# Two of eight source tiles looked up by matrix products in the plain aggregations of a graph network

**Trace summary.** The page is one execution under the profiler, slowest core; times in us unless marked ns, Lnnn a source line. Parts: engine busy times, 40 slices in busy tenths (PEclk is TensorE's granted clock), DMA queues, the critical chain, the costliest instruction groups (busy, mean ns, idle before and its releaser), DMA issues. The chain is left out here.

```text
span 11181.3 us, 197857 instructions
## 1 busy us (share of the span) xinstructions
PE 6637.9 (59%) x51651; PEld 4971.7 (44%) x51651; DVE 6457.7 (58%) x16266; ACT 2228.7 (20%) x6203; POOL 7463.6 (67%) x7880
## 2 busy tenths in 40 slices
PE   1677774333499995633333555586555487555488
PEld 1677773222344443422222333475333376333377
DVE  9899995333399996733323333784333685333586
ACT  0111110000022221000001222342222242222243
POOL 0677775777566661077765777696777696777597
PEclk9755555565555556866656777897777798777798
DMA  0110101000133231000002333002333101333200
GB/s 6 10 11 10 11 10 43 12 12 12 26 72 74 72 72 60 0 13 13 13 11 76 88 88 87 25 26 51 89 88 88 38 26 37 89 89 87 53 26 22
DMA packets 844773, 485.45 MB, mean 43 GB/s; under 512 B 600231, under 2 KB 790113, under 8 KB 843712
## 3 DMA queue, kind: packets, MB, share of 16 engines
q1 hardware_dynamic: 654178, 394.71, 12.8%
q0 software_dynamic: 183392, 90.24, 5.7%
q10 hardware_dynamic: 7166, 0.08, 0.2%
HBM read 417.07 MB, written 66.42 MB: 43 GB/s over the span
## 5 line engine op out<-in xcount | busy, mean ns | idle before, releaser
L1246 POOL DMA_INDIRECT xs<-node_table,idx x2448 | 2367.6, 967 | 1070.7 <-issue 778.7
L1013 POOL DMA_INDIRECT xs<-node_table,idx x1632 | 1643.3, 1007 | 1099.2 <-ACT idx L999 592.9
L1029 PE MATMUL acc<-hot,xs 128*32 128x128 f32 x4896 | 976.0, 380 | 1665.1 <-DMA xs<-node_table,idx 1500.3
L1308 DVE SCALAR_TENSOR_TENSOR act_z<-z,act_z 128x1024 f32<-128x1024 f32 x612 | 720.8, 1219 | 1708.2 <-ACT act_z L1274 1708.2
L1539 POOL TENSOR_TENSOR peak<-alpha,xs_again 128x256 f32<-128x256 f32 x2142 | 1521.4, 748 | 219.6 <-ACT alpha L1560 213.5
L1029 PEld LDWEIGHTS acc<-hot,xs 128*32 128x32 f32 x4896 | 726.3, 156 | 1915.2 <-issue 1587.5
L1604 PE MATMUL acc<-peak 128*128 128x128 f32 x9792 | 1337.5, 288 | 195.7 <-DVE sums L1626 186.8
L1353 PE MATMUL xt<-ident,xs 128*32 128x128 f32 x4896 | 532.0, 386 | 1550.1 <-DMA xs<-node_table,idx 1354.6
L1046 DVE TENSOR_TENSOR sums<-sums,acc 32x128 f32 x2448 | 662.0, 275 | 1317.7 <-PE acc L1029 1276.0
L1604 PEld LDWEIGHTS acc<-peak 128*128 128x128 f32 x9792 | 1202.4, 192 | 326.5 <-DVE sums L1626 280.7
L523 POOL DMA_INDIRECT records_by_destination<-recd_in,row_in x800 | 1071.7, 1340 | 367.7 <-issue 229.4
(11 more groups left out here) (240 smaller groups left out, 9949.3 us busy)
## 6 DMA issues: line engine op xcount, KB each, us to landing
locb<-loc_rows SPq DMA_DIRECT2D x306, 512.0 KB
xs<-node_table,idx POOLq DMA_INDIRECT x4080, 2.4
m_locb<-loc_rows SPq DMA_DIRECT2D x102, 512.0 KB
xwin<-node_table SPq DMA_DIRECT2D x2448, 16.0 KB
gathered<-xs SPq DMA_DIRECT2D x306, 128.0 KB
xs_again<-gathered SPq DMA_DIRECT2D x306, 128.0 KB, 2.1
c_sent_in<-messages_by_source SPq DMA_DIRECT2D x4, 3366.0 KB, 22.0
m_xwin<-node_table SPq DMA_DIRECT2D x816, 16.0 KB
```

The costliest lines, as they stand in the source:

```text
L1013: pool.indirect_dma_start(out=xs[:, h, D * u:D * u + D], out_offset=None, in_=htab, in_offset=bass.IndirectOffsetOnAxis(ap=idx[:, h, u:u + ...
L1029: last = pe.matmul(acc[0:D, u // 4, P * (u % 4):P * (u % 4) + P], xs[:, h, D * u:D * u + D], hot[:, h, u, :], start=True, stop=True)
L1246: pool.indirect_dma_start(out=xs[:, h, D * u:D * u + D], out_offset=None, in_=htab, in_offset=bass.IndirectOffsetOnAxis(ap=idx[:, h, u:u + ...
```

**Starting point.**

| | before |
|---|---|
| median of three runs | 11171.75 us |
| profiled execution, its own time | 11183.07 us |
| its span | 11181.3 us |
| PE / DVE / ACT / POOL busy | 59% / 58% / 20% / 67% of the span |
| TensorE's mean granted clock | 0.698 of 2.4 GHz |
| gathers of the two plain stages | 1632, from 1877.6 to 5845.6 us |

**Computes.**

```python
h = jnp.maximum(_layernorm(x, axis=-1), 0.0)
...
msgs = h[src]
agg = jax.ops.segment_sum(msgs, dst, num_segments=N_NODES)      # stage 0 (scaled by degrees, then @ W + b)
...
msgs = x[src]
out = jax.ops.segment_sum(msgs, dst, num_segments=num_nodes)    # stage 2
...
```

**Change tried.** Of the eight tiles of a half in stages 0 and 2, six are still gathered. The other two (256 edges) are looked up on the chip. The 3125 nodes lie as 125 lanes x 25 blocks of 32 features, node = 25 x lane + block. Per half: SyncE loads the lane and the block of each of the 256 source nodes, broadcast to all partitions; VectorE makes a lane one-hot (125x256, bf16); TensorE multiplies the whole node table, split into three bf16 pieces that sum to the f32 value, by it, 7 groups of 128 rows x 3 pieces = 21 products of 256 columns; VectorE keeps in each group only the rows of the right block (7 operations of up to 128x256 out of PSUM); TensorE folds these to 32x256 with 7 f32 products of 256 columns; ScalarE copies that out; TensorE turns it back to two tiles of 128x32, and ScalarE copies these beside the six gathered ones. The find and the fold are done one round ahead. The sorting part gains a transposed table of lanes and blocks in DRAM, and the node update writes the three pieces. Stage 1's aggregation keeps its old form under a new name.

```diff
+FAR = 2
+NEAR = HALF - FAR
+GROUPS = 7
+PAIRS = 4
...
+                    link(dve, dve.tensor_scalar(src_i[:, :], src_all[:, :], 5243.0, None, ALU.mult))
+                    link(dve, dve.tensor_scalar(src_i[:, :], src_i[:, :], 17, None, ALU.arith_shift_right))
+                    link(dve, dve.tensor_copy(src_parts[:, 0, :], src_i[:, :]))
+                    link(dve, dve.scalar_tensor_tensor(src_parts[:, 1, :], src_parts[:, 0, :], float(-NT5), src_all[:, :],
+                                                       ALU.mult, ALU.add))
+                    dve.sem_inc(keys_ready, 1)
+
+                    for q in range(STRIPS):
+                        strip = slice(D * q, D * q + D)
+                        link(dve, dve.tensor_copy(fold[strip, :], ident[strip, strip]))
+                        link(dve, dve.tensor_scalar(block_of[strip, :], iota[strip, 0:GROUPS], float(STRIPS), float(q),
+                                                    ALU.mult, ALU.add))
                     dve.wait_ge(act_done.sem, 2)
...
+                    if stage != 0:
+                        left = h_sb
+                        for q in range(3):
+                            got = pieces[:, q, :].rearrange("p (t d) -> p t d", d=D)
+                            link(dve, dve.tensor_copy(got, left[:, :, :]))
+                            if q < 2:
+                                link(dve, dve.tensor_tensor(tmp[:, :, :], left[:, :, :], got, ALU.subtract))
...
+                xs = sb(st, f"xs{stage}", [P, 2, HALF * D])
+                idx = sb(st, f"idx{stage}", [P, 2, NEAR], I32)
+                hot = sb(st, f"hot{stage}", [P, 2, HALF, P])
+                srcb = sb(st, f"srcb{stage}", [P, 2, 2, wide], F16)
+                lane_hot = sb(st, f"lane_hot{stage}", [NP5, 2, wide], BF16)
+                masked = sb(st, f"masked{stage}", [P, GROUPS, wide])
+                turned = sb(st, f"turned{stage}", [D, wide])
+                acc = ps(st, f"acc{stage}", [P, 2, 512])
+                found = ps(st, f"found{stage}", [P, PAIRS, 512])
+                folded = ps(st, f"folded{stage}", [D, 512])
...
+                    def load(j, h):
+                        for k in range(2):
+                            sp.dma_start(srcb[:, h, k, :],
+                                         src_rows[k, bass.ds(j * CHUNKS + (h * HALF + NEAR), FAR), :].rearrange(
+                                             "(o t) e -> o (t e)", o=1).to_broadcast([P, wide])
+                                         ).then_inc(src_loaded[h], 16)
+
+                    for h in range(2):
+                        load(0, h)
+                    with sp.Fori(0, last) as j:
+                        for h in range(2):
+                            sp.wait_ge(masked_ready, 2 * PAIRS * j + PAIRS * (h + 1))
+                            load(j + 1, h)
+
...
+                            for u in range(NEAR):
+                                pool.indirect_dma_start(
+                                    out=xs[:, h, D * u:D * u + D], out_offset=None, in_=htab,
+                                    in_offset=bass.IndirectOffsetOnAxis(ap=idx[:, h, u:u + 1], axis=0)
+                                ).then_inc(gathered[h], 16)
...
+                    def indices(j, h):
+                        act.wait_ge(part_ready, 16 * j + (8 * h + 8))
+                        act.activation(idx[:, h, :], src_all[:, bass.ds(j * CHUNKS + h * HALF, NEAR)], ACT.Copy
+                                       ).then_inc(idx_ready, 1)
+
+                    def folded_out(j, h):
+                        act.wait_ge(folded_ready, 2 * j + (h + 1))
+                        act.activation(turned[:, :], folded[:, 0:wide], ACT.Copy).then_inc(turned_ready, 1)
+
+                    def far_rows_out(j, h):
+                        act.wait_ge(rows_ready, 2 * j + (h + 1))
+                        act.wait_ge(part_ready, 16 * j + (8 * h + 8))
+                        act.activation(xs[:, h, D * NEAR:D * HALF], rows[:, 0:D * FAR], ACT.Copy
+                                       ).then_inc(rows_out, 1)
+
+                    def half(j, h):
+                        far_rows_out(*next_half(j, h))
+                        indices(j + 1, h)
+                        folded_out(j + 1, h)
+
...
+                    def find(j, h):
+                        pe.wait_ge(lanes_ready, 2 * j + (h + 1))
+                        for g in range(GROUPS):
+                            cols = slice(P * g, P * g + parts_of(g))
+                            at = wide * (g % 2)
+                            for q in range(3):
+                                done = pe.matmul(found[0:parts_of(g), g // 2, at:at + wide], pieces[:, q, cols],
+                                                 lane_hot[:, h, :], start=(q == 0), stop=(q == 2))
+                            if g % 2 or g == GROUPS - 1:
+                                done.then_inc(found_ready, 1)
+
+                    def fold_blocks(j, h):
+                        for g in range(GROUPS):
+                            if g in (0, 2, 4):
+                                pairs = PAIRS if g == 4 else g // 2 + 1
+                                pe.wait_ge(masked_ready, 2 * PAIRS * j + (PAIRS * h + pairs))
+                            done = pe.matmul(folded[:, 0:wide], fold[0:parts_of(g), :], masked[0:parts_of(g), g, :],
+                                             start=(g == 0), stop=(g == GROUPS - 1))
+                        done.then_inc(folded_ready, 1)
+
+                    def turn_back(j, h):
+                        pe.wait_ge(turned_ready, 2 * j + (h + 1))
+                        pe.wait_ge(rows_out, 2 * j + h)
+                        for v in range(FAR):
+                            done = pe.matmul(rows[:, D * v:D * v + D], turned[:, P * v:P * v + P], ident[0:D, 0:D],
+                                             start=True, stop=True)
+                        done.then_inc(rows_ready, 1)
+
+                    def sweep(j, h):
+                        pe.wait_ge(hot_ready, 2 * j + (h + 1))
+                        pe.wait_ge(rows_out, 2 * j + (h + 1))
+                        pe.wait_ge(gathered[h], 16 * NEAR * j + 16 * NEAR)
+                        for u in range(HALF):
+                            tile = j * CHUNKS + (h * HALF + u)
+                            if u % 4 == 0:
+                                pe.wait_ge(part_added, tile + 4)
+                            done = pe.matmul(acc[0:D, u // 4, P * (u % 4):P * (u % 4) + P],
+                                             xs[:, h, D * u:D * u + D], hot[:, h, u, :], start=True, stop=True)
+                            if u % 4 == 3:
+                                done.then_inc(part_ready, 4)
+
+                    def half(j, h):
+                        find(j + 1, h)
+                        turn_back(*next_half(j, h))
+                        sweep(j, h)
+                        fold_blocks(j + 1, h)
+
...
+                    def lanes_of(j, h):
+                        dve.wait_ge(src_loaded[h], 32 * j + 32)
+                        dve.tensor_scalar(lane_hot[:, h, :], srcb[0:NP5, h, 0, :], lanes[0:NP5, 0:1], None, ALU.is_equal
+                                          ).then_inc(lanes_ready, 1)
+
+                    def mask(j, h):
+                        for g in range(GROUPS):
+                            at = wide * (g % 2)
+                            if g % 2 == 0:
+                                dve.wait_ge(found_ready, 2 * PAIRS * j + (PAIRS * h + g // 2 + 1))
+                            done = dve.scalar_tensor_tensor(
+                                masked[0:parts_of(g), g, :], srcb[0:parts_of(g), h, 1, :], block_of[0:parts_of(g), g:g + 1],
+                                found[0:parts_of(g), g // 2, at:at + wide], ALU.is_equal, ALU.mult)
+                            if g % 2 or g == GROUPS - 1:
+                                done.then_inc(masked_ready, 1)
+
+                    def half(j, h, ahead, second, third):
+                        bases = window_starts(dve, base_i, j, h)
+                        if second:
+                            mask(j + 1, h)
+                        if ahead:
+                            windows_of(*next_half(j, h))
+                        for u in range(HALF):
+                            add(j, h, u, bases[u])
+                        if third:
+                            lanes_of(*next_half(j + 1, h))
+
...
-                aggregate(stage, src_all, local, base_i)
+                gather_and_aggregate(stage)
```

More of the change, by code:

```diff
@@ L96, in build @@
     loc_rows = scratch("loc_rows", [896, P])
+    src_rows = scratch("src_rows", [2, SLOTS, P], F16)
     xs_dram = scratch("gathered", [P, TILES * D])
@@ L112, in build @@
         base_i = sb(top, "base_i", [1, TILES], I32)
+        block_of = sb(top, "block_of", [P, GROUPS])
+        fold = sb(top, "fold", [P, D])
         loads = Count(sem("constant_loads"))
@@ L547, in build @@
```

(140 more changed lines are left out.)

**After the run.** The edit saved 4.3% of the run time.

The changed kernel takes 10687.61 us (median of four runs, 10684.43 to 10693.89) against 11171.49 us; the ratio is 0.9569, with a 95% interval of 0.9558 to 0.9581.

What follows compares the result with a forecast made beforehand. GpSimd's gathers bound stages 0 and 2; with TensorE deciding at 9.2 us a half, 1.4 x 204 = 285 us are won and about 55 given back: 10,940 us predicted, range 10,800 to 11,300 us.

Steps and rivals of the forecast that it cites:

- What bounds the kernel, and the most that can be won: Stages 0 and 2: GpSimd's gathers bound the kernel, 1.33 us each; at most some 2.6 us a half can be won.
- the high clock: Stages 0 and 2: nearly continuous products over 125 to 128 rows bring TensorE full clock, 8.6 us a half.
- the rival of half clock: Stages 0 and 2: clock stays half though TensorE is busy; 15 us a half, near 12,100 us; slower given 0.23.
- The cost of a TensorE step: Stages 0 and 2: at full clock a matmul instruction of 256 array columns steps in 0.134 us.
- The allowance for imperfect meshing: Stages 0 and 2: find, mask, sweep and adds mesh imperfectly, so 9.2 us a half is taken over TensorE's 8.6.
- The set-up and the filling of the pipeline: Splitting the table, new transposes and stores, and filling the pipeline give back about 55 us.
- 8.0 us for six gathers: Stages 0 and 2: GpSimd's six remaining gathers take about 8.0 us a half, against 10.7 for eight.

**Why the forecast was right in direction and too small.**

**The main cause of the outcome.** In the two plain stages GpSimd's issue of gathers set the pace, and the change took two of eight away: a half of eight tiles went from 10.69 to 8.05 us in stage 0 and from 10.49 to 8.03 us in stage 2, 520 us over 204 halves. With all eight gathers issued again beside the whole lookup, the kernel took 11232.6 us and a half 10.84 us, though TensorE's clock stayed at 0.90.

**What bounds the kernel, and the most that can be won: right.** The forecast put 1.33 us on a gather with its gap and at most 2.6 us a half on two of them. Measured are 2.64 and 2.46 us a half in the two stages. With six gathers and no lookup at all the kernel took 10662.9 us, so the change comes within 25 us of what leaving the two gathers out gives; the two plain stages themselves took 1846 us with the lookup and 1849 us without it.

**TensorE's clock: right, its reason not shown.** The forecast expected the high clock, against the rival of half clock (15 us a half, 12,100 us) drawn from a stretch of the kernel before that was 100% busy at 0.50. The clock was 1.00 in both changed stages. That counter-example holds mostly products over 32 rows; the new ones are over 125 to 128 rows, but no run here varied that alone, so why the two differ stays open. The Trainium skill, "TensorE: Matmul & The Clock Gate", section "What's actually happening", says that activity releases a throttle which holds the array at 1.2 GHz by default; the plain stages agree (0.58 and 0.64 when a third busy, 1.00 when full), and the stretch at 0.50 does not fit that sentence taken alone.

**The cost of a TensorE step: the first term that was mis-sized.** The forecast took 0.134 us for 256 array columns and summed 8.6 us a half; it measured 8.06. The 0.134 us are the busy time of a stretch of the attention (174.55 us) over its 1303 matmul instructions, and that is no step. Of the 1259 steps there between neighbouring products of the attention's sum, 939 are at most 0.115 us, and the median is 0.112. Four in a row, somewhat later in the same loop, show it:

```profile
7412.60 0.61 PE L1604 MATMUL acc<-peak 128*128 128x128 f32 x4
```

The last of the four lasts 0.275 us by itself, so three steps make the other 0.336. What lifts the mean is longer steps at waits (180 of the 1259 are 0.20 to 0.30 us) and the tail of each burst. In the changed kernel the median step is 0.109 us in the find (bf16 weights, 97 ns a load) and in the sweep (32 columns of f32 weights, 110 ns a load), and 0.216 us in the fold, whose products have twice the columns; so the kind of weights hardly matters. With the joints between groups the find took 2.50 us (forecast 2.8), the sweep 1.77 (2.1), the fold 3.23 (3.3) and the turning 0.56 (0.4). That the fold came out right is luck: 14 instructions of twice 0.134 us make 3.75 and not 3.3, and with that the sum would have been 9.1 us. Adding seven products to the find cost 0.107 us each. The Trainium skill, "TensorE: Matmul & The Clock Gate", section "Wait — 56ns, not 53.3ns?", gives N / 2.4 GHz + about 2.5 ns from start to start for warm back-to-back matmuls, by which 256 columns are estimated at 109 ns; the median step agrees, and the added products do within 2 ns.

**The allowance for imperfect meshing: the step that failed most.** The forecast added 0.6 us a half, to 9.2. Nothing of it came: find, turning, sweep and fold stand end to end, with TensorE busy in all of 600 us, since the lookup runs a round ahead and each one's partner on VectorE or ScalarE finishes within another's time. VectorE had room: it was busy in 459 of 600 us and waited 135 of them for the find, and seven masks took 2.82 us where 2.9 were forecast. The forecast's 9.2 us a half against 8.05 make 1.15 x 204 = 235 us, about half from this allowance and half from the step above: nearly all of the 252 us by which the forecast was high.

**The set-up and the filling of the pipeline: somewhat too dear.** Forecast 55 us, found about 25 between the two profiled executions: 8 before stage 0, the rest in the two stages and small differences elsewhere.

**What the forecast did not see.** TensorE sets the new pace, with GpSimd right behind: a gather less left a half at 8.06 us, and seven products more cost 150 us. But seven products less did not help; they cost 43 us. VectorE's one-hots (1.2 us a half) hold up a gather that starts beside them. Under TensorE's pace it starts in their last 0.5 us and loses 0.38 us; let loose, it meets them whole and takes up to 2.27 us instead of 0.94, and a half takes 8.28 us. With the one-hots taken out of that kernel as well it took 10577.7 us, 7.48 us a half. The forecast had the right 8.0 us for six gathers only because the mean gather of before (1020 ns) already held this loss, spread over eight; that part was luck.

**What to carry to other kernels.**

Where the issue of indirect gathers sets the pace and TensorE is a third busy near half clock, look for work that TensorE can take over: here it ran at the high clock and was hidden whole, which the stretch that is full at 0.50 does not promise for every kernel. Size a TensorE step from the starts of products that follow each other without a wait, not from a stretch's busy time over its count. If every stage of a pipeline has a round of distance, take the busiest engine's sum as the pace and leave the allowance for meshing to the range. Before cutting the pace-setter further, look at which operations the next engine will meet at its own pace: an engine let loose here ran slower than one kept in step.

**What the runs showed of the hardware.**

A VectorE `tensor_tensor` of 128x1024 f32 out of and into SBUF holds up a GpSimd gather that starts beside it, until it ends: 0.94 us alone, 1.33 with the last 0.5 us of the one-hots beside it, 1.88 and 2.27 with nearly all or all of their 1.2 us. Each of these ends 0.81 to 0.83 us after the one-hots, and so do all 124 gathers of the changed kernel that start in them from 2000 to 2600 and from 4900 to 5300 us. What counts is the start, and not the overlap: another 124 gathers there had run for 0.5 to 0.6 us when the one-hots began over their last 0.4, and took 0.946 us on average. How far a gather must have run to be let through was not the same in all kernels, and stays open. The masks (one operand from PSUM), the adds and the small copies beside it left it at 0.946 us on average. The Trainium skill, "SBUF — State Buffer", section "Who interferes with whom", says that a VectorE instruction with two SBUF inputs contends with a GpSimd instruction that reads SBUF; the gather reads its indices there, and these runs agree, though none took the index read away. The full overlap cost 1.33 us for 1.20 us of one-hots.

TensorE's step from start to start over 256 array columns at a clock of 1.00 was 0.109 us with bf16 weights of 128 columns and with f32 weights of 32, and 0.112 us with f32 weights of 128.

TensorE's clock was 0.90 to 1.00 through two stages in which most of the products were 32 columns wide or only 256 columns long, and 0.55 to 0.64 in the same stages without the lookup.
